# The opening of a convolution kernel: first five rows in two pieces, 12 opening products, statistics and v four blocks later

**Profile.** One profiled execution on the slowest core, in us unless ns is written; L12 is line 12 of the kernel. 1 busy time (PEld: TensorE's weight loads), 2 busy tenths in 40 slices (PEclk: granted clock), 3 DMA queues, 4 the chain that ended last, 5 costly groups with the idle time before them and its releaser, 6 DMA issues.

```text
span 1187.6 us, 16085 instructions; the slowest of 8 cores (1180.9 to 1187.6 us)
## 1 busy us (share of the span) xinstructions
PE 1165.0 (98%) x6402; PEld 977.8 (82%) x6402; DVE 955.7 (80%) x1132; ACT 585.9 (49%) x994; POOL 138.2 (12%) x248
## 2 busy tenths in 40 slices
PE   8999999999999999999999999999899999999998
PEld 6888877777777777777777777788799999999998
DVE  2687649899989999988999998994555776777887
ACT  4233355656565566666656656642120443334455
POOL 2011020101010101010001001001210111111100
PEclk9999999999999999999999999999898999999999
DMA  9889744675757566767476757452949987778534
GB/s 278 298 279 334 229 147 133 140 199 136 185 131 208 125 174 165 178 161 183 132 177 166 175 156 157 114 150 58 263 141 253 271 253 255 256 241 262 180 116 163
DMA packets 44806, 226.11 MB, mean 190 GB/s; under 512 B 6956, under 2 KB 8842, under 8 KB 28699
## 3 DMA queue, kind: packets, MB, share of 16 engines
q0 software_dynamic: 20576, 119.95, 37.8%
q1 hardware_dynamic: 23786, 102.07, 28.5%
q10 hardware_dynamic: 370, 3.07, 0.8%
HBM read 146.90 MB, written 77.41 MB: 189 GB/s over the span
## 4 chain that ended last, share of the span: by engine, by line
PE 84%; DVE 6%; ACT 5%; DMA 2%; issue 1%; SPq 0%; ACTq 0%; DVEq 0%
PE banks L827 46%; PE banks L1102 15%; PE banks L1037 10%; PE banks L843 8%; DVE v_sum_b L1161 4%; ACT x_turned L1508 1%; DMA dw_all<-in_dw_rep 1%; DMA lag_coef<-coef 1%; ACT v_last_tap L1574 1%; PE banks L849 1%; ACT x_moving L1508 1%; PE banks L812 1%; PE banks L950 1%; PE banks L902 1%; DVE x_turned L1147 1%
## 5 line engine op out<-in xcount | busy, mean ns | idle before, releaser
L827 PE MATMUL banks<-x_moving,x_turned 128*128 128x480 f32 x3072 | 746.1, 397 | 0.0
L827 PEld LDWEIGHTS banks<-x_moving,x_turned 128*128 128x128 f32 x3072 | 575.3, 188 | 150.8 <-issue 65.1
L1161 DVE SCALAR_TENSOR_TENSOR v_sum_a<-v_rows_a,v_dw,v_sum_a 96x1024 f32<-96x1024 f32 (+2 forms) x168 | 272.9, 1647 | 18.8 <-ACT v_sum_a L1570 16.0
L1161 DVE SCALAR_TENSOR_TENSOR v_sum_b<-v_rows_b,v_dw,v_sum_b 96x1024 f32<-96x1024 f32 (+1 forms) x161 | 271.5, 1710 | 18.9 <-ACT v_sum_b L1570 16.2
L1700 ACT ACTIVATE y<-banks,bias_all 128x128 f32<-128x128 f32 x384 | 109.6, 368 | 160.6 <-PE banks L1102 160.6
L1438 DVE TENSOR_TENSOR bands<-constants,spread 128x264 f32<-128x264 f32 x384 | 140.6, 424 | 0.7 <-PE banks L1102 0.2
L843 PE MATMUL banks<-v_x,w_fold 96*96 96x512 f32 x256 | 131.7, 595 | 4.4 <-ACT v_rows_b L1548 3.7
L1508 ACT ACTIVATE x_moving<-x_turned_raw 128x768 fp32r<-128x768 f32 x110 | 87.6, 834 | 96.7 <-PE banks L827 75.8
L1037 PE MATMUL banks<-out_w,v_in 97*128 97x128 f32 x1016 | 122.7, 280 | 0.6 <-DVE x_even L1395 0.6
L1037 PEld LDWEIGHTS banks<-out_w,v_in 97*128 97x128 f32 x1016 | 119.4, 196 | 0.8 <-issue 0.7
L1147 DVE TENSOR_TENSOR x_turned<-x_turned_raw,x_turned 128x1152 fp32r<-128x1152 f32 x64 | 86.4, 1350 | 41.1 <-ACT x_turned L1508 41.0
(11 more groups left out here) (242 smaller groups left out, 636.4 us busy)
## 6 DMA issues: line engine op xcount, KB each, us to landing
x_turned_raw<-in_x_tiles SPq DMA_DIRECT2D x64, 576.0 KB, 6.8
v_x<-in_x_units POOLq DMA_DIRECT2D x32, 768.0 KB, 10.7
v_in<-v SPq DMA_DIRECT2D x32, 768.0 KB, 6.1
v<-v_last_tap POOLq DMA_DIRECT2D x31, 768.0 KB, 10.8
x_in<-in_x_blocks SPq DMA_DIRECT2D x24, 768.0 KB, 7.7
out<-y POOLq DMA_DIRECT2D x72, 256.0 KB, 5.2
v_x<-in_x_units POOLq DMA_DIRECT2D x12, 1024.0 KB, 10.4
v<-v_sum_a POOLq DMA_DIRECT2D x16, 768.0 KB, 7.5
```

The lines of the kernel that those rows point to most:

```text
L827: ins = nc.tensor.matmul(bank(k)[:, 0:LAGN], xt[:, slot, start:start + 128], xm[:, p, first:first + 5, :].rearrange("p s c -> p (s c)"), s ...
L1161: return nc.vector.scalar_tensor_tensor(made, rows, v_dw[:, t:t + 1], made, ALU.mult, ALU.add)
```

**Timings so far.**

- time, median of 3: 1187.8 us (1187.46 to 1188.77)
- profiled execution: 1189.38 us; its slowest core spans 1187.6 us
- the eight cores' spans: 1180.9 to 1187.6 us, mean granted clock 0.993 to 0.997
- busy share of the span: PE 98%, DVE 80%, ACT 49%, POOL 12%
- the chain that ended last: PE 84%, DVE 6%, ACT 5%, DMA 2%
- L827 products: 3072, 746.1 us busy
- ACT copy of a 128x256 half of a tail: 0.62 us, two to a row
- ACT copy of a moving row, 128x768: 0.83 us

**Reference program.**

```python
# x: (8, 96, 256, 256) float32; one image to a core
# layer 0
n = gn(x)                                       # 32 groups
qkv = dwconv3x3(conv1x1(n, qkv_w), qkv_dw_w)    # 3*96 channels
q, k, v = split(qkv)                            # 6 heads of 16 channels, over all pixels
attn = softmax(normalize(q) @ normalize(k).T * 16 ** -0.5)   # 16 x 16 for each head
x = x + conv1x1(attn @ v, proj_w)
# layer 1
n = gn(x)
w = mlp(mean(n))                                # a 3x3 filter for each channel of each image
x = x + dwconv3x3(n, w) + bias
```

**Change tried.** The first five rows are loaded in ten pieces: first, for all five, what phases 0 to 3 need (196 KB for rows 0 and 1, 393 KB for row 2, which is split into high and low, 295 KB for rows 3 and 4), then the rest of each. The rounding, the low half and the tail of row 2 are cut in the same way, and TensorE waits before block 0 for the first pieces and before block 4 for the others. There are 12 opening products of 384 columns in place of 40 of 480. The statistics, their folding, and the first v pair come four blocks later in the count, with the last v pair where it was.

```diff
+FIRST_PHASES = 4
+FIRST_END = [HALO + FIRST_PHASES, HALO + FIRST_PHASES, 2 * HALO + FIRST_PHASES, HALO + FIRST_PHASES, HALO + FIRST_PHASES]
...
-STATS_STEP = 2.9
-EARLY = 80
-V_FIRST = 91
+STATS_STEP = 3.1
+EARLY = 84
+V_FIRST = 95
...
-WARM = 40
+WARM = 12
...
-            for row in range(RAW_RING):
+            for row in range(FIRST_ROWS):
+                a, b = 0 if is_inner(row) else HALO * C, FIRST_END[row] * C
+                sp.dma_start(raw[:, row, a:b], x_tiles[row, :, a:b]).then_inc(first_loaded[row], 16)
+            for row in range(FIRST_ROWS):
+                a, b = FIRST_END[row] * C, LINE if is_inner(row) else (HALO + PHASES) * C
+                sp.dma_start(raw[:, row, a:b], x_tiles[row, :, a:b]).then_inc(raw_loaded[row], 16)
+            for row in range(FIRST_ROWS, RAW_RING):
                 row_load(row)
...
-                if p == 0:
+                if r == 0 and p == 0:
+                    pe.wait_ge(first_moving, FIRST_ROWS)
+                    pe.wait_ge(first_tail, 1)
+                elif p == (FIRST_PHASES if r == 0 else 0):
                     pe.wait_ge(xm_written, row + HALO + 1)
                     pe.wait_ge(tail_written, r + 1)
...
-            pe.wait_ge(xm_written, 1)
+            pe.wait_ge(first_moving, 1)
             for _ in range(WARM):
-                nc.tensor.matmul(bank(T_BANK)[0:C, 0:LAGN], xm[:, 0, 0, :], xm[:, 0:5, 0, :], start=True, stop=True)
+                nc.tensor.matmul(bank(T_BANK)[0:C, 0:FIRST_PHASES * C], xm[:, 0, 0, :], xm[:, 0:FIRST_PHASES, 0, :],
+                                 start=True, stop=True)
...
-            for row in range(HALO, FIRST_ROWS):
+            cut = FIRST_END[HALO] * C
+            for made, ready, a, b in ((first_low, first_high, 0, cut), (lo_written, hi_written, cut, LINE)):
+                dve.wait_ge(ready, 1)
+                nc.vector.tensor_tensor(xt[:, HALO, LO_LINE + a:LO_LINE + b], raw[:, HALO, a:b],
+                                        xt[:, HALO, a:b].bitcast(f32), ALU.subtract).then_inc(made, 1)
+            for row in range(HALO + 1, FIRST_ROWS):
                 low_half(row)
...
-            for row in range(FIRST_ROWS - 1):
-                moving_half(row)
-                high_half(row)
-            tail(HALO)
-            moving_half(FIRST_ROWS - 1)
+            def first_moving_half(row):
+                eng.wait_ge(first_loaded[row], 16)
+                a, b = HALO * C, (HALO + FIRST_PHASES) * C
+                copy(xm[:, 0:FIRST_PHASES, row, :],
+                     raw[:, row, a:b].rearrange("p (t c) -> p t c", c=C)).then_inc(first_moving, 1)
...
+            for row in range(FIRST_ROWS):
+                first_moving_half(row)
+                if row == HALO:
+                    copy(xt[:, HALO, 0:cut], raw[:, HALO, 0:cut]).then_inc(first_high, 1)
+            tail_part(0, FIRST_PHASES, first_low, first_tail)
+            for row in range(HALO + 1):
+                rest_moving_half(row)
+            copy(xt[:, HALO, cut:LINE], raw[:, HALO, cut:LINE]).then_inc(hi_written, 1)
+            for row in range(HALO + 1, FIRST_ROWS):
+                rest_moving_half(row)
+            tail_part(FIRST_PHASES, PHASES, lo_written, tail_written)
+            high_half(HALO + 1)
+            high_half(HALO + 2)
             tail(HALO + 1)
-            high_half(FIRST_ROWS - 1)
```

More of the change, by code:

```diff
@@ L516, in build @@
         selections_loaded, w_2T_loaded = sem("selections_loaded"), sem("w_2T_loaded")
+        first_loaded = [sem(f"first_loaded_{n}") for n in range(FIRST_ROWS)]
+        first_moving, first_high, first_low, first_tail = (sem("first_moving"), sem("first_high"), sem("first_low"),
+                                                           sem("first_tail"))
         xm_written, hi_written, lo_written = sem("xm_written"), sem("hi_written"), sem("lo_written")
@@ L1575, in v_begin, with rest_moving_half, tail_part @@
                                          ACT.Identity, scale=v_dw[:, TAPS - 1:TAPS]).then_inc(v_last_made, 1)
-            for row in range(FIRST_ROWS - 1):
-                moving_half(row)
-                high_half(row)
-            tail(HALO)
-            moving_half(FIRST_ROWS - 1)
+            def first_moving_half(row):
[3 more added lines that the diff above has]
+                     raw[:, row, a:b].rearrange("p (t c) -> p t c", c=C)).then_inc(first_moving, 1)
+            def rest_moving_half(row):
+                eng.wait_ge(raw_loaded[row], 16)
+                a, b = (HALO + FIRST_PHASES) * C, (HALO + PHASES) * C
+                copy(xm[:, FIRST_PHASES:PHASES, row, :],
+                     raw[:, row, a:b].rearrange("p (t c) -> p t c", c=C)).then_inc(xm_written, 1)
+            def tail_part(a, b, low_ready, made):
+                eng.wait_ge(low_ready, 1)
+                slot = xt[:, HALO, :]
+                tails = slot[:, TAIL_LINE:ROW].rearrange("p (t c) -> p t c", c=128)
+                hi = slot[:, HALO * C:(HALO + PHASES) * C].rearrange("p (t c) -> p t c", c=C)
+                lo = slot[:, LO_LINE + 2 * HALO * C:LO_LINE + LINE].rearrange("p (t c) -> p t c", c=C)
+                copy(tails[:, a:b, C:128], hi[:, a:b, 2 * CHUNK:C].bitcast(f32))
+                copy(tails[:, a:b, 0:C], lo[:, a:b, :].bitcast(f32)).then_inc(made, 1)
+            cut = FIRST_END[HALO] * C
+            for row in range(FIRST_ROWS):
[11 more added lines that the diff above has]
+            high_half(HALO + 2)
             tail(HALO + 1)
-            high_half(FIRST_ROWS - 1)
             for blk in range(BLOCKS):
```

**Outcome.** New time over old: 0.9982, so close to no change.

The changed kernel took 1186.28 us (median of 24) beside 1188.18 us for the kernel before on the same chip: a ratio of 0.9982, with a 95% interval of 0.9975 to 0.9990. That is about 2.1 us faster, with 1.2 to 3.0 us in the interval. The profiled execution took 1184.51 us; its cores span 1177.7 to 1181.8 us.

What follows compares the result with a forecast made beforehand. TensorE's pace was taken as the bound, and the first five rows' load as the opening's. First product 6.1 us earlier, less 2.2 us of slow products, puts block 4 about 4 us earlier: 1183.8 us, range 1181.2 to 1187.2.

Steps and rivals of the forecast that it cites:

- Where TensorE's pace decides all: Whole span: TensorE, busy 98%, sets the pace; all after the opening hangs on when its first correlation product runs.
- First product near 11.0, 6.1 us earlier: Opening: 1,376 KB landed by 9.83, plus half-width moving copy (about 0.4) and half a tail (about 0.6).
- The opening products end near 9 and leave 2 us; about a dozen slow products cost 2.2 us: Opening: twelve narrower products leave a gap; about a dozen real products then run slow, 0.18 us dearer each.
- Block 4 some 4 us earlier: Start of block 4: the net lead, about 4 us, after part of the earlier first product is given back.
- The seventh row costs nothing or up to 1 us: After the opening: seventh row ready near 38, its block starting near 40, so a cost of 0 to 1 us.
- The shift of statistics and v keeps things where they were: Statistics to v: four blocks (5.3 us) later in count, about the same in time; VectorE follows.

**Why the prediction was right in its way and too large in its size.**

**The main cause.** The kernel is faster because the first real product comes 4.5 us earlier (12.21 in place of 16.72 us, mean of the eight cores), as four of the eight phases need only part of the first five rows. It gains no more than about 2 us because TensorE then runs at its slow level: with only 12 opening products it stands still for 3.4 to 4.5 us before the first real one, and the first 30 real products take 8.57 us in place of 6.65. With 28 opening products in place of 12, and nothing else changed, the 30 took 6.70 us and the kernel 1183.52 us, 0.9966 of before. With 12 opening products as the only change to the kernel before, the 30 took 8.59 us and the kernel 1189.79 us, 1.0014 of before. So with opening products that reach the first real one, loading and rounding the rows in two pieces, with the later block numbers, is worth 4.6 us (1183.52 beside 1188.12), and the cut to 12 gives some 2 of them back (2.1 at the last v pair, in the traces).

The Trainium skill, in "TensorE: Matmul & The Clock Gate", section "What's actually happening", says that "the default state is throttled, and activity releases the throttle", and its section "Why this matters for your kernels" that idle gaps between bursts bring the slow level back. These runs agree: over all six kernels a pause of 3.0 us or more before the first real product was followed by slow products on every core, one of at most 1.8 us on none. All the long pauses followed 12 opening products. On five of the eight cores of the changed kernel, and on all eight of the kernel before with 12, the granted clock fell to 0.50 after the opening products had ended, so there the fast level was lost again; on the other three it isn't shown that the 12 had reached it.

**Where TensorE's pace decides all (right).** The lead at the coefficients, 2.6 us, was still there 763 us later, where it was 3.1 us. VectorE followed, though it has under a tenth of slack in the v stage (busy 570 of the 630 us from 140 to 770 us before).

**First product near 11.0, 6.1 us earlier (mis-sized: 12.2, 4.5 us).** Two terms. The prediction took the bytes that had landed by 9.83 us in whole rows and let the same bytes land by then in small pieces. They did not: the last of the five first pieces was taken up at 10.82 on the slowest core, and the first real product came at 12.10. The delay begins with the third row's first piece, taken up at 8.84 (mean of the cores); the same 786 KB in whole rows, the first two, had been taken up by 6.65. From 3 to 8 us the DMA moved 202 GB/s on the mean of the cores where it had moved 257. The windows of the slowest core of each kernel, before and then after, are near the far ends of this:

```profile
3.00:8.00 5.00, 2.43 (x6) 1.00 0.97 279
...
3.00:8.00 5.00, 3.80 (x12) 1.00 0.89 185
```

The Trainium skill, in "DMA: Bandwidth & Descriptors", section "Bandwidth", advises batches of 1 MiB or more for at least 75% of the peak. The trace agrees in direction, 196 to 393 KB a transfer against 393 to 590 KB; that the size is the reason was not tried. The other term is that the sum took 17.11 us, from the slowest core, as the start before, where the mean of the cores was 16.72.

**The opening products end near 9 and leave 2 us; about a dozen slow products cost 2.2 us (right in kind and in cost, the pause mis-sized).** They ended at 8.35, and the pause was 3.75 us on the slowest core. The cost was 8.57 - 6.65 = 1.9 us. That the slow level would come back was the step that carried the prediction, and it held.

**Block 4 some 4 us earlier (mis-sized: 2.6 us at the coefficients).** This follows from the first product's two terms above. The rest of the rows was ready by 15.7, earlier than block 4, as forecast.

**The seventh row costs nothing or up to 1 us (right).** ScalarE took it up at 36.69, where it had been 36.73, and TensorE had no wait at it.

**The shift of statistics and v keeps things where they were (the step was right, its worth missed).** It was counted at nothing; in the traces it takes 0.5 to 0.6 us off the stretch to the last v pair, by shorter waits for ScalarE's v copies (3.9 us in place of 4.4). It isn't needed to keep the lead: without it the kernel took 1184.85 us, 0.9977 of before, with an interval that overlaps that of the whole change. A theory that TensorE, running ahead, would stand still for VectorE's rectangle sums there was wrong.

**1183.8 us against 1186.28, and the chances.** The measured ratio, 0.9982, is a gain of 0.18%. So the likelier outcome of the prediction, faster by over 0.2% with a chance of 0.76, did not come, and the one it gave 0.19, within 0.2%, did; the interval of 0.10 to 0.25% reaches both. The trace has a lead of 3.1 us at the last v pair and the times show 2.1 (1.2 to 3.0). The cores' spans, over the executions that the ratios count, say where the rest goes: the mean of the eight cores fell by 3.2 us, from 1183.22 (27 executions of the kernel before, beside the experiments) to 1180.06 (21 of the changed one), and that of the slowest core only by 2.4, from 1185.90 to 1183.50. The time follows the slowest core. What follows the last v pair took 393.9 to 399.6 us on the eight cores of the kernel before and 394.4 to 397.7 after, and TensorE's clock has a part in that spread: from 790 to 1170 us the mean granted clock reads 0.99 on cores 5 and 7 before and on cores 1, 3, 5 and 6 after, which took 393.9 to 397.0 us, and 0.98 on the others, which took 396.8 to 399.6. Why the slowest core gains less than the mean stays open.

**What to carry to other kernels.**

When the first real matmul is brought forward, the opening products have to be kept long enough to reach it: count them from the trace, so that they end as the data is ready, and look at the length of the first group of real products (here 6.7 or 8.6 us for 30) and not only at its start. Take the start over all cores and not from the slowest one, and don't assume that the same bytes come as soon in smaller pieces. Work of another engine that waits for this engine's own results moves forward with it: here the schedule by block number needn't have been shifted to keep the lead.

**What the runs showed of the hardware that was not expected.**

The granted clock doesn't always show the slow level. In all six traces it reads 1.00 during the first opening products, which are slow, and on cores 0 to 2 of the changed kernel it reads 1.00 while the first real products come some 0.4 us apart, and 1.00 while they come 0.22 us apart. On its cores 3 to 7, and on all eight of the kernel before with 12 opening products, it reads 0.50 while they are slow. So a reading of 0.50 was right here, and one of 1.00 has to be checked by the spacing of the products.

And 12 opening products (4.15 us of work from 4.20) followed by a pause gave no faster start: on the slowest core the real products were slow from 12.1 to 17, some 5 us, where in the kernel before the opening products were slow from 5.57 to about 11.5. The cores differ in this: with 12 opening products and then the pause, the granted clock was back at 1.00 from about 3 us (core 3, 12.2 to 15.2) to 5 us (core 5, 12.5 to 17.4) after the first real product. Whether those 12 do anything at all was not tried.
